# Attention and router loop: norms to ScalarE, tail keys' values to ScalarE and GpSimd, three TensorE steps later

## The chip, the cores and the metric

One core of a Trainium2 chip runs the whole program. The metric is the device time of one execution in microseconds (us). TensorE multiplies matrices, VectorE, ScalarE and GpSimd (POOL in the profile) do element-wise work, SyncE (SP) issues the DMA transfers. Each engine takes its own instructions strictly in order; engines wait for each other by semaphores.

## The reference, cut to what matters

```
x    : 1 x 4096 x 512      context c : 1 x 3202 x 512      (float32)
q = layernorm(x) Wq' + bq;  k = c Wk';  v = c Wv' + bv
x1 = x + softmax(q k' / sqrt(512)) v Wo' + bo
xn = layernorm(x1);  gates = softmax(xn w_router)          16 experts
the two best experts of each row; position of each row within its expert (running count), 512 places per expert
y  = x1 + sum over the two: gate * (silu(xn w_gate) * (xn w_fc)) w_proj
```

## The kernel before, in words

The weights of the attention are folded into the keys (`kT`) and the values (`vv`) by a setup phase. Then `attend` runs over 32 tiles of 128 rows (queries), and `experts` runs the 16 experts with the rows gathered by the table that `attend` wrote. The change touches `attend` alone.

3202 keys are 25 key tiles of 128 (NK) and a **tail** of 2 keys. All products are three half-precision passes (`three_passes`, L41). Scores are computed transposed, keys on the partitions, in 7 chunks of 4 key tiles (the last has one).

In step t of the loop each engine works on several tiles at once. TensorE does `scores` of tile t+1, chunk by chunk, then `times_values` of tile t: 25 tiles k=0 to 24, each three matmuls of 512 columns. Small work of other tiles stands between the value tiles at fixed places: `row_sum(t)` behind k=0, `greatest(t + 1)` (L1234, transposes the per-partition maximum) behind k=3, `spread(t + 1)` (L1240, broadcasts the maximum as m_b) behind k=6, `logits(t - 1)` (L1274, the router's product) behind k=12, and `places(t - 1)` (L1284, the running count) behind k=23.

ScalarE copies each chunk of scores out of PSUM (L898), later takes the exponentials (L909) in three groups and rounds them (L918). VectorE's order in a step is: `residual(t - 1)` (x1, its statistics), the running `maximum` over the 7 chunks of tile t+1 with the norms and halves of tile t-1's rows and tile t+2's query between them, `inverse(t)` of the sums, `shift` (two folds of the maximum that end at L1005, the maximum over partitions, the query's block transposition, m_b's copy L1015, three subtractions L1018), `route(t - 1)` (the two best experts), `low` (the rounded-off rest of the exponentials) and `place(t - 1)` between its second and third part. GpSimd does `deviation` (power -0.5 of the variance), `add_bias(t)` (xb = x + bo, L827), `deviation_q`, `sums(t + 1)` (L858 to L863, adds the exponentials of all key tiles, waits for them group by group), and `scatter(t - 1)` (L844, writes the table). The two tail keys' part of the output is added on VectorE in `residual` (L1044).

The order of SyncE is written out in `step` at L772. It waits for xb of `add_bias(t)` so that x can be loaded anew, and behind that wait come the stores and loads of tile t-1 and of query t+2:

```
if more_x:
    sp.wait_ge(xb_rdy, t + 1)
    load_x(t + 1)
if post:
    store_x1(t - 1)
    store_rows(t - 1)
    store_row_blocks(t - 1)
if more_q:
    load_xq(t + 3)
if post:
    load_row_blocks(t - 1)
if turn_q:
    turn_query(t + 2)
```

`load_row_blocks` brings the transposed rows (`xrT`) that `logits` waits for; it waits until the store before it has landed. `turn_query` does the same for the query `qt` that `scores` waits for.

Of the kernel before, what the change touches and what calls it, by code (L numbers as in the profile page):

```python
# [21 lines left out]
ALU = mybir.AluOpType  # L22
ACT = mybir.ActivationFunctionType
# [571 lines left out]
def attend(nc, v):  # L595
# [24 lines left out]
    with ExitStack() as c_:  # L620
# [13 lines left out]
        p_tail = buf("p_tail", [P, TAIL], F32)  # L634
        p_held = buf("p_held", [P, TAIL], F32)
        sum4 = buf("sum4", [P, CH, P], F32)
# [62 lines left out]
        qb_rdy, qb_out = sem("qb_rdy"), sem("qb_out")  # L699
        rinv_rdy = sem("rinv_rdy")  # L700
        x_ld = sem("x_ld")
# [25 lines left out]
        with nc.Block() as block:  # L727
# [76 lines left out]
            def _(pool):  # L804
# [19 lines left out]
                def add_bias(t):  # L824
                    pool.wait_ge(x_ld, 16 * (t + 1))
                    wait_for(pool, x1_rdy, t)
                    pool.tensor_tensor(xb[:], x_in[:], bo_row[:], ALU.add).then_inc(xb_rdy, 1)  # L827

# [19 lines left out]
                def deviation_q(t):  # L848
                    pool.wait_ge(q_var, t - 1)
                    pool.tensor_tensor(rstd_q[:], var_q[:], nhalf[:], ALU.pow).then_inc(q_rstd, 1)  # L850

# [12 lines left out]

                def step(t, h, post, more, more_q):
                    if post:
                        deviation(t - 1)
                        add_bias(t)
                    if more_q:
                        deviation_q(t + 2)  # L870
                    if more:
                        sums(t + 1, 1 - h)
                    if post:
                        scatter(t - 1)

                add_bias(0)
                sums(0, 0)
                step(0, 0, False, True, True)
                step(1, 1, True, True, True)
                with pool.Fori(1, NT // 2 - 1) as m:  # L880
# [3 lines left out]
                step(NT - 1, 1, True, False, False)  # L884
                deviation(NT - 1)
                scatter(NT - 1)
                pool.wait_ge(scat, 32 * NT)

            @block.scalar
            def _(act):  # L890
# [28 lines left out]

                def rows_high(t):  # L920
                    act.wait_ge(xs_rdy, t + 1)
                    wait_for(act, r_out, 16 * t)
                    wait_for(act, rb_rdy, t)
                    act.activation(row16[:, 0:D], xs2[:], ACT.Copy, scale=XN_S).then_inc(xs_hi, 1)

# [5 lines left out]

                def query_high(t):
                    act.wait_ge(q_xs, t - 1)
                    wait_for(act, qb_rdy, t - 2)
                    act.activation(q16[:, 0:D], xqs[:], ACT.Copy, scale=XN_S).then_inc(q_hi, 1)

                def step(t, h, post, more, more_q, copies=True):
                    for c in range(NCH if more and copies else 0):
                        copied(t + 1, 1 - h, c)
                        if c == 2 and post:  # L940
                            rows_high(t - 1)
                        if c == 4 and more_q:
                            query_high(t + 2)
                    if post and not more:
                        rows_high(t - 1)
                    if more:
                        tail_exp(t + 1)
                        exponentials(t + 1, 1 - h, 0)
                        exponentials(t + 1, 1 - h, 1)
                        high(t + 1, 1 - h, 0)  # L950
                    if more:
                        exponentials(t + 1, 1 - h, 2)
                        high(t + 1, 1 - h, 1)
                    if post:
                        router_sum(t - 1)
                    if more:
                        high(t + 1, 1 - h, 2)
# [32 lines left out]
            def _(dve):  # L990
# [35 lines left out]
                def inverse(t):  # L1026
                    dve.wait_ge(pt_rdy, t + 1)
                    dve.tensor_tensor(rs_v[:], p_tail[:, 0:1], p_tail[:, 1:2], ALU.add)
                    dve.tensor_copy(p_held[:], p_tail[:])
                    dve.drain()  # L1030
# [4 lines left out]
                    dve.drain()  # L1035
                    dve.reciprocal(rinv[:], rs_v[:]).then_inc(rinv_rdy, 1)

                def residual(t):
# [3 lines left out]
                    wait_for(dve, x1_out, 16 * t)  # L1042
                    for i in range(TAIL):
                        dve.scalar_tensor_tensor(out=x1[:], in0=v_tail[:, i, :], scalar=p_held[:, i:i + 1],  # L1044
                                                 in1=x1[:] if i else acc[:], op0=ALU.mult, op1=ALU.add)
                        dve.drain()
                    dve.scalar_tensor_tensor(out=x1[:], in0=x1[:], scalar=rinv[:], in1=xb[:],
                                             op0=ALU.mult, op1=ALU.add).then_inc(x1_rdy, 1)
# [4 lines left out]
                    dve.drain()  # L1053
                    dve.tensor_scalar(var_e[:], mv[:, 1:2], EPS, None, ALU.add).then_inc(mv_rdy, 1)

                def normed(t):
                    dve.wait_ge(rs_rdy, t + 1)
                    dve.tensor_scalar(xs2[:], x1[:], mv[:, 0:1], rstd[:], ALU.subtract, ALU.mult).then_inc(xs_rdy, 1)

                def rows_low(t):  # L1060
                    dve.wait_ge(xs_hi, t + 1)
                    dve.scalar_tensor_tensor(out=row16[:, D:2 * D], in0=xs2[:], scalar=XN_S, in1=row16[:, 0:D],
                                             op0=ALU.mult, op1=ALU.subtract).then_inc(xs_lo, 1)
# [59 lines left out]
                def query(t, c):  # L1123

                    if c == 3:
                        dve.wait_ge(q_ld, 16 * (t - 1))
                        dve.bn_stats(st_q[:], xq[:])
                        dve.drain()
                        dve.bn_aggr(mv_q[:], st_q[:])
                        dve.drain()  # L1130
                        dve.tensor_scalar(var_q[:], mv_q[:, 1:2], EPS, None, ALU.add).then_inc(q_var, 1)
                    if c == 4:
                        dve.wait_ge(q_rstd, t - 1)
                        dve.tensor_scalar(shift_q[:], mv_q[:, 0:1], rstd_q[:], 1.0, ALU.mult, ALU.subtract)
                        dve.drain()
                        dve.tensor_scalar(xqs[:], xq[:], rstd_q[:], shift_q[:], ALU.mult, ALU.subtract).then_inc(q_xs, 1)
                    if c == 5:
# [3 lines left out]

                def step(t, h, post, more, more_q):
                    if post:
                        residual(t - 1)
                    for c in range(NCH if more else 0):
                        maximum(t + 1, 1 - h, c)
                        if c == 2 and post:
                            normed(t - 1)
                            rows_low(t - 1)
                        if c == 3 and post:  # L1150
# [3 lines left out]
                    if not more:  # L1154
                        normed(t - 1)
                        rows_low(t - 1)
# [5 lines left out]
                    if post:  # L1162
                        route(t - 1)
                    if more:
                        low(t + 1, 1 - h, 0)
                        low(t + 1, 1 - h, 1)
                    if post:
                        place(t - 1)
                    if more:
                        low(t + 1, 1 - h, 2)  # L1170

# [14 lines left out]
                for g in range(NG):  # L1186
                    low(1, 1, g)
                step(1, 1, True, True, True)
                with dve.Fori(1, NT // 2 - 1) as m:
                    for h in range(2):  # L1190
                        step(2 * m + h, h, True, True, True)
                step(NT - 2, 0, True, True, False)
                step(NT - 1, 1, True, False, False)
                residual(NT - 1)
                normed(NT - 1)
                rows_low(NT - 1)
# [9 lines left out]
            def _(pe):  # L1206
# [40 lines left out]
                def times_values(t, post, more):  # L1247
                    wait_for(pe, x1_rdy, t)
                    ends = [b - 1 for a, b in groups]
                    for k in range(NK):  # L1250
# [7 lines left out]
                        if k == 0:  # L1258
                            row_sum(t)
                        if more and k == 3:  # L1260
                            greatest(t + 1)
                        if more and k == 6:
                            spread(t + 1)
                        if post and k == (12 if more else 18):
                            logits(t - 1)
                        if post and k == (23 if more else NK - 1):
                            places(t - 1)
# [19 lines left out]

                def step(t, post, more):
                    for c in range(NCH if more else 0):
                        scores(t + 1, c)  # L1290
                    if more:
                        tail_scores(t + 1)
                    times_values(t, post, more)

# [13 lines left out]
                times_values(0, False, True)  # L1308
                step(1, True, True)
                with pe.Fori(2, NT - 2) as t:  # L1310
# [522 lines left out]
```

## Time and profile before

| | us |
|---|---|
| median of 3 runs (1820.82 to 1825.42) | 1821.96 |
| the profiled execution's own time | 1826.18 |
| its span, first to last instruction | 1824.5 |
| TensorE (PE) matmuls busy | 1620.5 (89%) |
| VectorE (DVE) busy | 1253.2 (69%) |
| GpSimd (POOL) busy | 735.4 (40%) |
| ScalarE (ACT) busy | 602.0 (33%) |
| DMA, mean | 85 GB/s |

Busy time counts instructions that work, not waits. Matmuls overlap in the pipeline, so the busy time of TensorE isn't the sum of their durations. The attention loop lies from about 220 to 1460 us of the span, the experts behind it. Clock is the granted TensorE clock as a share of 2.4 GHz; its lower level is 1.2 GHz.

### The profile page before, as it was taken

To read this page: it belongs to the slowest core of one execution; us is meant where nothing else is said; L and a number is where in the kernel's file an instruction comes from. 1 tells how busy PE (TensorE), PEld (TensorE's weight loads), DVE (VectorE), ACT (ScalarE), POOL (GpSimd) and SP (SyncE) were. 2 spreads that over 40 slices of the span, in tenths; PEclk is the share of its full clock that TensorE was granted. 3 is DMA by queue.
4 is the path that set the end of the run, shared out by engine and by line. 5 is a ranking of instruction groups with operands and counts; after the bars stand their busy time and mean duration, and the time that the engine had idled before them with its cause. 6 is when DMAs were issued, how large, how long until landed. Compare 5 with 4: busy or idle time off the path is not lost. (4 is left out here: it accounts for less than half of the span.)

```text
span 1824.5 us, 40730 instructions
## 1 busy us (share of the span) xinstructions
PE 1620.5 (89%) x15565; PEld 1057.9 (58%) x15565; DVE 1253.2 (69%) x2427; ACT 602.0 (33%) x902; POOL 735.4 (40%) x708
## 2 busy tenths in 40 slices
PE   8999989999988999989999889999899459999974
PEld 4444856667766667756677666677566125455530
DVE  4443368788778787787887787877878455555524
ACT  2343332333322332333333223323333024454530
POOL 1100143454433454334544334543345254656640
PEclk9999999999999999999999999999999669999985
DMA  4310113222222222222222222222321257989969
GB/s 150 88 47 6 54 42 65 52 46 46 59 64 56 52 46 46 69 58 57 47 46 59 64 57 51 46 46 68 58 52 31 46 158 188 203 217 219 199 84 369
DMA packets 339922, 155.75 MB, mean 85 GB/s; under 512 B 268642, under 2 KB 285026, under 8 KB 339876
## 3 DMA queue, kind: packets, MB, share of 16 engines
q1 hardware_dynamic: 317424, 111.05, 25.2%
q0 software_dynamic: 16896, 35.42, 10.1%
q10 hardware_dynamic: 5556, 8.66, 1.3%
q8 instruction: 29, 0.48, 0.1%
q14 instruction: 17, 0.14, 0.0%
HBM read 95.04 MB, written 60.06 MB: 85 GB/s over the span
## 5 line engine op out<-in xcount | busy, mean ns | idle before, releaser
L45 PE MATMUL sc<-qt,kT 128*128 128x128 f16 x3100 | 520.8, 219 | 3.4 <-POOL before L821 3.4
L46 PE MATMUL sc<-qt,kT 128*128 128x128 f16 x3100 | 520.9, 219 | 0.0
L47 PE MATMUL sc<-qt,kT 128*128 128x128 f16 x3100 | 520.8, 219 | 0.0
L45 PE MATMUL acc<-vv,pT 128*128 128x512 f16 x800 | 316.6, 396 | 15.2 <-DVE pT L1024 7.8
L47 PE MATMUL acc<-vv,pT 128*128 128x512 f16 x800 | 316.0, 395 | 0.0
L46 PE MATMUL acc<-vv,pT 128*128 128x512 f16 x800 | 315.4, 394 | 0.0
L45 PEld LDWEIGHTS sc<-qt,kT 128*128 128x128 f16 x3100 | 303.3, 98 | 8.8 <-POOL before L821 3.9
L46 PEld LDWEIGHTS sc<-qt,kT 128*128 128x128 f16 x3100 | 303.3, 98 | 2.2
L47 PEld LDWEIGHTS sc<-qt,kT 128*128 128x128 f16 x3100 | 303.3, 98 | 0.0
L858 POOL TENSOR_TENSOR sum<-s_T 128x512 f32<-128x512 f32 x32 | 72.8, 2274 | 400.5 <-ACT s_T L909 400.5
L858 POOL TENSOR_TENSOR sum<-sum,s_T 128x512 f32<-128x512 f32 (+1 forms) x160 | 208.7, 1305 | 31.9 <-issue 17.4
L898 ACT ACTIVATE s_T<-sc 128x512 f32<-128x512 f32 (+1 forms) x224 | 118.2, 545 | 231.9 <-PE sc L47 216.9
L998 DVE TENSOR_TENSOR rm<-rm,s_T 128x512 f32<-128x512 f32 (+1 forms) x160 | 129.8, 811 | 73.2 <-ACT s_T L898 57.9
L909 ACT ACTIVATE s_T<-s_T,e_bias 128x1024 f32<-128x1024 f32 (+1 forms) x96 | 112.8, 1179 | 110.2 <-DVE s_T L1018 110.2
L1473 POOL DMA_INDIRECT y_dram<-o_sb,sidx x64 | 102.4, 1600 | 100.0 <-ACT o_sb L1516 84.4
L47 PEld LDWEIGHTS acc<-vv,pT 128*128 128x128 f16 x800 | 80.7, 101 | 103.3 <-issue 15.3
L45 PEld LDWEIGHTS acc<-vv,pT 128*128 128x128 f16 x800 | 85.7, 107 | 93.7 <-issue 17.6
L1024 DVE TENSOR_TENSOR pT<-s_T,pT 128x1024 f16<-128x1024 f32 (+1 forms) x96 | 127.7, 1354 | 6.1 <-ACT pT L918 6.1
L46 PEld LDWEIGHTS acc<-vv,pT 128*128 128x128 f16 x800 | 80.8, 101 | 80.4 <-issue 11.2
L1018 DVE TENSOR_TENSOR s_T<-s_T,m_b 128x1024 f32<-128x1024 f32 (+1 forms) x96 | 116.2, 1266 | 2.9
L918 ACT ACTIVATE pT<-s_T 128x1024 f16<-128x1024 f32 (+1 forms) x96 | 104.3, 1087 | 27.5 <-PE acc L47 26.6
L1234 PE MATMUL ps_x<-ident,rm 128*128 128x128 f32 x32 | 11.9, 370 | 93.9 <-DVE rm L1005 93.9
(292 smaller groups left out, 2891.6 us busy)
## 6 DMA issues: line engine op xcount, KB each, us to landing
xq<-in_x_dram SPq DMA_DIRECT2D x32, 256.0 KB, 2.9
x_in<-in_x_dram SPq DMA_DIRECT2D x32, 256.0 KB, 2.8
raw_g<-in_L_ffn_w_gate_dram SPq DMA_DIRECT2D x16, 512.0 KB
raw_f<-in_L_ffn_w_fc_dram SPq DMA_DIRECT2D x16, 512.0 KB
raw_p<-in_L_ffn_w_proj_dram SPq DMA_DIRECT2D x16, 512.0 KB, 3.6
y_dram<-x SPq DMA_DIRECT2D x32, 256.0 KB, 2.9
rows_dram<-row SPq DMA_DIRECT2D x32, 256.0 KB, 2.0
blocks_r<-row_bl SPq DMA_DIRECT2D x32, 256.0 KB, 2.0
```

Source lines behind the costliest of these rows:

```text
L45: pe.matmul(out, s_hi, m_hi, start=first, stop=False)
L46: pe.matmul(out, s_hi, m_lo, start=False, stop=False)
L47: return pe.matmul(out, s_lo, m_hi, start=False, stop=last)
L858: pool.tensor_tensor(sum4[:, 0:b - a, :], before_it, s_T[h][:, a:b, :], ALU.add)
L898: act.activation(s_T[h][:, a:b, :].rearrange("p k c -> p (k c)"), sc[c % 3][:, 0:(b - a) * P], ACT.Copy).then_inc(sc_cp, 1)
L909: act.activation(s_T[h][:, a:b, :], s_T[h][:, a:b, :], ACT.Exp, bias=e_bias[:], scale=SM / (XN_S * CTX_S)).then_inc(ex_rdy, 1)
L918: act.activation(pT[:, 0, a:b, :], s_T[h][:, a:b, :], ACT.Copy).then_inc(p_hi, 1)
L998: dve.tensor_tensor(rm[:, 0:b - a, :], so_far, s_T[h][:, a:b, :], ALU.max)
L1018: dve.tensor_tensor(s_T[h][:, a:b, :], s_T[h][:, a:b, :], m_b[:].unsqueeze(1).to_broadcast([P, b - a, P]), ALU.subtract).then_inc(sub_rdy, 1)
L1024: dve.tensor_tensor(pT[:, 1, a:b, :], s_T[h][:, a:b, :], pT[:, 0, a:b, :], ALU.subtract).then_inc(p_lo, 1)
L1234: pe.transpose(ps_x[:, 0:P], rm1[:], ident[:]).then_inc(mx_pe, 1)
L1473: pool.indirect_dma_start(y_dram, bass.IndirectOffsetOnAxis(ap=sidx[:, e, j:j + 1], axis=0), o_sb[:, e % 2, j, :], None, bounds_check=Y_LA ...
```

## The change: what it does

- VectorE's `normed` goes; ScalarE's `rows_high` subtracts the mean (`neg_mean`) and scales by `rstd` in its own copy. The query's norm goes from VectorE to ScalarE's `query_high`, its shift to GpSimd's `deviation_q`.
- `inverse` also multiplies the tail probabilities by the inverse (`p_rel`); ScalarE's new `tail_values` weights the two tail keys' values (`v_rel`); GpSimd's `add_bias` adds both to xb behind x + bo. `add_bias(t)` moves from behind `deviation` to the end of GpSimd's step, behind `sums(t + 1)`. `residual` is left with one operation for x1.
- `greatest` goes from k=3 to k=8, `spread` from k=6 to k=10, `logits` from k=12 to k=16, `places` from k=23 to behind the first chunk of scores of the next step; with it `place` on VectorE and `scatter` on GpSimd are taken a step later.

The order of SyncE has no edit.

```diff
@@ GpSimd
 def add_bias(t):
     pool.wait_ge(x_ld, 16 * (t + 1))
     wait_for(pool, x1_rdy, t)
-    pool.tensor_tensor(xb[:], x_in[:], bo_row[:], ALU.add).then_inc(xb_rdy, 1)
+    pool.tensor_tensor(xb[:], x_in[:], bo_row[:], ALU.add)
+    for i in range(TAIL):
+        pool.drain()
+        pool.wait_ge(vr_rdy, TAIL * t + i + 1)
+        added = pool.tensor_tensor(xb[:], xb[:], v_rel[:, i, :], ALU.add)
+    added.then_inc(xb_rdy, 1)
 def deviation_q(t):
-    pool.tensor_tensor(rstd_q[:], var_q[:], nhalf[:], ALU.pow).then_inc(q_rstd, 1)
+    pool.tensor_tensor(rstd_q[:], var_q[:], nhalf[:], ALU.pow)
+    pool.drain()
+    pool.tensor_tensor(mr_q[:], mv_q[:, 0:1], rstd_q[:], ALU.mult)
+    pool.drain()
+    pool.tensor_tensor(shift_q[:], ones_f[:, 0:1], mr_q[:], ALU.subtract).then_inc(q_rstd, 1)
-def step(t, h, post, more, more_q):
+def step(t, h, post, more, more_q, placed=True):
     if post:
         deviation(t - 1)
-        add_bias(t)
+    if post and placed:
+        scatter(t - 2)
     if more_q:
         deviation_q(t + 2)
     if more:
         sums(t + 1, 1 - h)
-    if post:
-        scatter(t - 1)
+    add_bias(t)
...
@@ ScalarE
 def rows_high(t):
+    act.wait_ge(mv_rdy, t + 1)
+    wait_for(act, rb_rdy, t)
+    act.activation(xs2[:], x1[:], ACT.Identity, bias=neg_mean[:]).then_inc(xs_rdy, 1)
     act.wait_ge(xs_rdy, t + 1)
+    act.wait_ge(rs_rdy, t + 1)
     wait_for(act, r_out, 16 * t)
-    wait_for(act, rb_rdy, t)
-    act.activation(row16[:, 0:D], xs2[:], ACT.Copy, scale=XN_S).then_inc(xs_hi, 1)
+    act.activation(row16[:, 0:D], xs2[:], ACT.Copy, scale=rstd[:]).then_inc(xs_hi, 1)
+def tail_values(t):
+    act.wait_ge(rinv_rdy, t + 1)
+    wait_for(act, xb_rdy, t)
+    for i in range(TAIL):
+        act.activation(v_rel[:, i, :], v_tail[:, i, :], ACT.Copy, scale=p_rel[:, i:i + 1]).then_inc(vr_rdy, 1)
 def query_high(t):
+    act.wait_ge(q_rstd, t - 1)
+    wait_for(act, qb_rdy, t - 2)
+    act.activation(xqs[:], xq[:], ACT.Identity, bias=shift_q[:], scale=rstd_q[:]).then_inc(q_xs, 1)
...
@@ VectorE
 def inverse(t):
-    dve.tensor_copy(p_held[:], p_tail[:])
...
-    dve.reciprocal(rinv[:], rs_v[:]).then_inc(rinv_rdy, 1)
+    dve.reciprocal(rinv[:], rs_v[:])
+    dve.drain()
+    wait_for(dve, vr_rdy, TAIL * t)
+    dve.tensor_scalar(p_rel[:], p_tail[:], rinv[:], None, ALU.mult).then_inc(rinv_rdy, 1)
 def residual(t):
-    for i in range(TAIL):
-        dve.scalar_tensor_tensor(out=x1[:], in0=v_tail[:, i, :], scalar=p_held[:, i:i + 1],
-                                 in1=x1[:] if i else acc[:], op0=ALU.mult, op1=ALU.add)
-        dve.drain()
-    dve.scalar_tensor_tensor(out=x1[:], in0=x1[:], scalar=rinv[:], in1=xb[:],
+    wait_for(dve, xs_rdy, t)
+    dve.scalar_tensor_tensor(out=x1[:], in0=acc[:], scalar=rinv[:], in1=xb[:],
                              op0=ALU.mult, op1=ALU.add).then_inc(x1_rdy, 1)
...
@@ VectorE, step
     maximum(t + 1, 1 - h, c)
+    if c == 1 and post and placed:
+        place(t - 2)
...
-    if post:
-        place(t - 1)
@@ TensorE
-                if more and k == 3:
+                if more and k == 8:
                     greatest(t + 1)
-                if more and k == 6:
+                if more and k == 10:
                     spread(t + 1)
-                if post and k == (12 if more else 18):
+                if post and k == 16:
                     logits(t - 1)
-                if post and k == (23 if more else NK - 1):
+                if post and not more and k == NK - 1:
                     places(t - 1)
...
     scores(t + 1, c)
+    if c == 0 and placed:
+        places(t - 2)
```

## Rows read from the trace of the kernel before

**Rows 1.** Windows (stretch, length, busy us of each engine, TensorE's clock, DMA)
```profile
781.20:819.00 37.80, 34.38 (x403) 25.15 (x404) 31.43 (x63) 12.16 (x19) 17.27 (x17) 1.00 0.25 55
1418.60:1421.10 2.50, 2.50 (x9) 1.11 (x8) 1.48 (x1) 0.25 (x1) 1.91 (x3) 0.51 0.11 36
```

**Rows 2.** TensorE's waits over the span (us in total, times, longest)
```profile
PE ps_x L1234 <- DVE rm L1005: 93.9, 30, 3.5
```

**Rows 3.** Timeline of TensorE (start, us, line, operation, idle before), one step and the tail
```profile
702.94 0.33 PE L1234 MATMUL ps_x<-ident,rm 128*128 128x128 f32 x1 [3.41 <-DVE rm L1005]
704.55 0.63 PE L45 MATMUL acc<-vv,pT 128*128 128x512 f16 x1
704.98 0.63 PE L46 MATMUL acc<-vv,pT 128*128 128x512 f16 x1
...
711.04 0.38 PE L45 MATMUL acc<-vv,pT 128*128 128x512 f16 x1
...
718.85 0.22 PE L45 MATMUL sc<-qt,kT 128*128 128x128 f16 x1
...
1417.31 0.61 PE L45 MATMUL acc<-vv,pT 128*128 128x512 f16 x1 [7.37 <-DVE x L1047]
...
1453.52 0.29 PE L1274 MATMUL ps_m<-w_r,xrT 128*128 128x32 f16 x4 [17.67 <-DMA xrT<-blocks_r]
```

**Rows 4.** VectorE: timeline, and the line of m_b's copy
```profile
244.87 0.29 DVE L1015 COPY m_b<-ps_y 128x128 f32<-128x128 f32 x1 [0.23 <-PE ps_y L1240]
704.01 1.24 DVE L1069 STREAM_TRANSPOSE q_bl<-q 128x1024 f16<-128x1024 f16 x1
706.50 0.29 DVE L1015 COPY m_b<-ps_y 128x128 f32<-128x128 f32 x1 [1.26 <-PE ps_y L1240]
706.89 3.63 DVE L1018 TENSOR_TENSOR s_T<-s_T,m_b 128x1024 f32<-128x1024 f32 x3
...
712.04 1.30 DVE L1075 SCALAR_TENSOR_TENSOR hit<-lg,m,rev 128x16 f32<-128x16 f32 x1
...
727.44 0.69 DVE L998 TENSOR_TENSOR rm<-s_T 128x512 f32<-128x512 f32 x1 [0.18 <-issue]
...
741.39 0.29 DVE L1005 TENSOR_TENSOR rm<-rm 128x128 f32<-128x128 f32 x1
...
1432.78 0.23 DVE L1075 SCALAR_TENSOR_TENSOR hit<-lg,m,rev 128x16 f32<-128x16 f32 x1
...
L1015 DVE COPY m_b<-ps_y x32: 291/292/293, 219.7 to 1398.0; 128x128 f32<-128x128 f32 x32
```

**Rows 5.** Timeline of GpSimd
```profile
232.54 0.72 POOL L860 TENSOR_TENSOR sum<-sum 128x256 f32<-128x256 f32 x1
...
709.37 2.28 POOL L858 TENSOR_TENSOR sum<-s_T 128x512 f32<-128x512 f32 x1 [12.14 <-ACT s_T L909]
712.04 2.67 POOL L858 TENSOR_TENSOR sum<-sum,s_T 128x512 f32<-128x512 f32 x2 [0.39 <-issue]
...
720.94 0.46 POOL L863 TENSOR_TENSOR sum<-sum 128x128 f32<-128x128 f32 x1
...
728.55 1.26 POOL L827 TENSOR_TENSOR xb<-x_in,bo_row 128x512 f32<-128x512 f32 x1
```

**Rows 6.** Waits of SyncE's queue (us in total, times, longest)
```profile
SPq L735 <- POOL xb L827: 572.3, 31, 20.5
```

**Rows 7.** Timeline of ScalarE
```profile
730.99 0.63 ACT L924 ACTIVATE row<-xs 128x512 f16<-128x512 f32 x1 [2.40 <-DVE xs L1058]
```

**Rows 8.** Timeline of SyncE's queue (a row is the issue, not the transfer)
```profile
730.00 0.35 SPq L735 DMA_DIRECT2D x_in<-in_x_dram  x1
730.58 0.37 SPq L739 DMA_DIRECT2D y_dram<-x  x1
...
1446.32 0.33 SPq L753 DMA_DIRECT2D blocks_r<-row_bl  x1
1448.34 2.81 SPq L748 DMA_DIRECT2D xrT<-blocks_r  x4
```

More of the change, by code:

```diff
@@ L634, in attend @@
         p_tail = buf("p_tail", [P, TAIL], F32)
-        p_held = buf("p_held", [P, TAIL], F32)
+        p_rel = buf("p_rel", [P, TAIL], F32)
+        v_rel = buf("v_rel", [P, TAIL, D], F32)
+        neg_mean = buf("neg_mean", [P, 1], F32)
+        mr_q = buf("mr_q", [P, 1], F32)
         sum4 = buf("sum4", [P, CH, P], F32)
@@ L699, in attend @@
         qb_rdy, qb_out = sem("qb_rdy"), sem("qb_out")
-        rinv_rdy = sem("rinv_rdy")
+        rinv_rdy, vr_rdy = sem("rinv_rdy"), sem("vr_rdy")
         x_ld = sem("x_ld")
@@ L872, in step @@
                         sums(t + 1, 1 - h)
-                    if post:
-                        scatter(t - 1)
-                add_bias(0)
+                    add_bias(t)
                 sums(0, 0)
                 step(0, 0, False, True, True)
-                step(1, 1, True, True, True)
+                step(1, 1, True, True, True, False)
                 with pool.Fori(1, NT // 2 - 1) as m:
@@ L885, in _ @@
                 deviation(NT - 1)
+                scatter(NT - 2)
                 scatter(NT - 1)
@@ L932, in query_high @@
                 def query_high(t):
+                    act.wait_ge(q_rstd, t - 1)
+                    wait_for(act, qb_rdy, t - 2)
+                    act.activation(xqs[:], xq[:], ACT.Identity, bias=shift_q[:], scale=rstd_q[:]).then_inc(q_xs, 1)
                     act.wait_ge(q_xs, t - 1)
-                    wait_for(act, qb_rdy, t - 2)
                     act.activation(q16[:, 0:D], xqs[:], ACT.Copy, scale=XN_S).then_inc(q_hi, 1)
@@ L945, in step @@
                         rows_high(t - 1)
+                        tail_values(t)
                     if more:
+                        tail_values(t)
                         tail_exp(t + 1)
@@ L1053, in residual @@
                     dve.drain()
[L1054 to L1058, printed above, removed]
+                    dve.tensor_scalar(neg_mean[:], mv[:, 0:1], -1.0, None, ALU.mult)
+                    dve.tensor_scalar(var_e[:], mv[:, 1:2], EPS, XN_S ** -2, ALU.add, ALU.mult).then_inc(mv_rdy, 1)
                 def rows_low(t):
                     dve.wait_ge(xs_hi, t + 1)
-                    dve.scalar_tensor_tensor(out=row16[:, D:2 * D], in0=xs2[:], scalar=XN_S, in1=row16[:, 0:D],
+                    dve.scalar_tensor_tensor(out=row16[:, D:2 * D], in0=xs2[:], scalar=rstd[:], in1=row16[:, 0:D],
                                              op0=ALU.mult, op1=ALU.subtract).then_inc(xs_lo, 1)
@@ L1125, in query @@
                     if c == 3:
+                        wait_for(dve, q_xs, t - 2)
                         dve.wait_ge(q_ld, 16 * (t - 1))
@@ L1131, in query @@
                         dve.tensor_scalar(var_q[:], mv_q[:, 1:2], EPS, None, ALU.add).then_inc(q_var, 1)
[L1132 to L1136, printed above, removed]
                     if c == 5:
@@ L1140, in query, with step @@
                                                  op0=ALU.mult, op1=ALU.subtract).then_inc(q_lo, 1)
-                def step(t, h, post, more, more_q):
+                def step(t, h, post, more, more_q, placed=True):
                     if post:
@@ L1146, in step @@
                         maximum(t + 1, 1 - h, c)
+                        if c == 1 and post and placed:
+                            place(t - 2)
                         if c == 2 and post:
-                            normed(t - 1)
-                            rows_low(t - 1)
+                                rows_low(t - 1)
                         if c == 3 and post:
@@ L1154, in step @@
                     if not more:
-                        normed(t - 1)
+                        place(t - 2)
                         rows_low(t - 1)
@@ L1163, in step @@
                         route(t - 1)
-                    if more:
-                        low(t + 1, 1 - h, 0)
-                        low(t + 1, 1 - h, 1)
-                    if post:
-                        place(t - 1)
-                    if more:
-                        low(t + 1, 1 - h, 2)
+                    for g in range(NG if more else 0):
+                        low(t + 1, 1 - h, g)
                 dve.wait_ge(wr_hi, 1)
@@ L1187, in _ @@
                     low(1, 1, g)
-                step(1, 1, True, True, True)
+                step(1, 1, True, True, True, False)
                 with dve.Fori(1, NT // 2 - 1) as m:
@@ L1193, in _ @@
                 step(NT - 1, 1, True, False, False)
+                place(NT - 2)
                 residual(NT - 1)
-                normed(NT - 1)
                 rows_low(NT - 1)
@@ L1286, in places, with step @@
                               start=False, stop=True).then_inc(pos_pe, 1)
-                def step(t, post, more):
+                def step(t, post, more, placed=True):
                     for c in range(NCH if more else 0):
                         scores(t + 1, c)
+                        if c == 0 and placed:
+                            places(t - 2)
                     if more:
                         tail_scores(t + 1)
+                    else:
+                        places(t - 2)
                     times_values(t, post, more)
@@ L1308, in _ @@
                 times_values(0, False, True)
-                step(1, True, True)
+                step(1, True, True, False)
                 with pe.Fori(2, NT - 2) as t:
```

## The prediction

> **What bounds the kernel now.** Four views, in this order. The window of one step of the attention phase [rows 1] says how much of it TensorE works: of 37.80 us at clock 1.00 it is busy 34.38. TensorE's waits [rows 2] name the hole: `greatest`, the transpose of the maximum (L1234), waits for VectorE's last maximum (L1005) 30 times, 93.9 us in all. TensorE's timeline [rows 3] shows one: 3.41 us idle at 702.94, then value matmuls about 0.43 us apart (704.55, 704.98) instead of 0.215, the clock's lower level of 1.2 GHz. Last the other engines: VectorE's maximum is late because its queue is full from the subtraction (706.89) on [rows 4], GpSimd idles 12.14 us until the exponentials arrive [rows 5], and **SyncE waits 572.3 us, 31 times, for xb** [rows 6]. That last row costs nothing today; the prediction turns on it.
>
> I measure steps by the start of m_b's copy (L1015), of 32 tiles: tile 1's at 244.87, tile 31's, the last, at 1398.0 [rows 4]. The 30 intervals between average 38.44 us. The step in rows 1, less its idle time, leaves 34.4 us of TensorE work, and the rest of the average is 3.1 of hole (93.9/30) and about 1 of low clock behind it. The work splits into 25 value tiles of 0.65 (711.04 to 718.85 is 12 tiles and a places [rows 3]), 16.2; scores with the tail 17.3; odds 0.8.
>
> **The change, part by part.**
>
> *VectorE loses* two tail additions, `normed`, `shift_q`, `xqs` and the p_held copy: four operations on 512 columns, at 0.69 for an untroubled maximum of that width (727.44 [rows 4]) at most 2.8, the rest 1 us at most; it gains `p_rel`, neg_mean and two drains, 0.5. `place`, some 2 us of small operations, moves behind the second chunk of the next tile's maxima. Between residual and L1005 VectorE is then about 1 us a step shorter; the bounds are 0 and 2; either way it ends nothing once item 6 below holds.
>
> *TensorE.* `greatest` moves from k=3 to k=8, so it is asked for 5 x 0.65 = 3.25 us later, nearly the whole hole. `logits` moves to k=16, `places` into the next step's scores; the matmuls are the same, so nothing is added by themselves.
>
> *ScalarE* gets two norms and two tail products, 4 x 0.63 = 2.5 us a step by its own 512-wide L924, 0.63 [rows 7], with 2.40 us of idle time ahead of that one alone. They hide beside TensorE's scores.
>
> *GpSimd.* `add_bias(t)` was one 1.26 us addition right behind `deviation`, at 728.55 [rows 5]. It is now three additions (one needs ScalarE's products, there long before), and it stands behind `sums(t + 1)`. GpSimd runs in order, so xb is now finished only after the sums of the next tile's exponentials.
>
> *SyncE's program isn't touched, and this is where it hurts.* Its step t begins with the wait for xb of `add_bias(t)`, then loads x, and only then issues `store_x1`, `store_rows`, `store_row_blocks` and `load_row_blocks` of tile t-1, and `turn_query(t + 2)`. Before, 729.81 (xb) is followed at once by 730.00 and 730.58 [rows 5, 8]. After, all of these stand behind `sums(t + 1)`. And TensorE at k=16 of `values(t)` waits in `logits(t - 1)` for the row blocks that this queue loads. No deadlock: the sums need `spread(t + 1)`, which stands at k=10, ahead of it. But the two engines now wait for each other once in every step:
>
> 1. m_b to the end of the sums. First sum from +2.87 to +5.15, next one at +5.54 [rows 4, 5]. The rest took 9.36 us (712.04 to 721.40), partly held up by VectorE, whose `route` was running. Now `route` waits for the same logits, so the sums run alone: four of 1.27 (2.67 for two and the gap of 0.14), the narrow ones 0.46, 0.72 as at 232.54, and 0.46 [rows 5], and six gaps of 0.14: 7.6. End at +13.1.
> 2. Three additions of 1.26 with 0.14 ahead of each: xb at +17.3.
> 3. SyncE: load_x 0.19 later, pitch 0.58, so blocks_r goes out at +1.94 (fourth of the queue). In the tail of the phase it takes 2.02 from that store to the loads and 5.18 from there to the logits (1446.32, 1448.34, 1453.52 [rows 8, 3]). Five transfers of 256 KB now leave in one burst: I add 0.5. Together 9.7: logits start at +27.0.
> 4. TensorE: logits 0.2 and k=17 to 24, 8 x 0.65 = 5.2. It has been idle for 23.8 us (it is done with k=16 at +3.2). Behind an idle stretch of 7.37 us, ended at 1417.31 [rows 3], it ran at 1.2 GHz until 1421.1 (clock 0.51 [rows 1]), half of these 3.8 us lost: 1.9. Sum 7.3.
> 5. Scores 17.3. Their query is there in time: turn_query follows the blocks' issues, some 14.4 behind xb, while TensorE gets there 9.7 + 7.3 = 17.0 behind it.
> 6. Nine value tiles, `greatest`, then m_b, which stands on VectorE behind the query's transpose (704.01 + 1.24 = 705.25, 2.3 behind the matmul at 702.94 [rows 3, 4]): 5.9 + 0.1 + 2.3 = 8.3. The maximum is no wait now: while TensorE does the scores VectorE keeps up with it, and behind the last score come ScalarE's query norm and copies, 0.9, two maxima and the query's low half, 1.7, the inverse, 1.2, and the two folds, 0.8: L1005 is done 4.6 us behind the scores, and k=8 at 5.9.
>
> Sum 27.0 + 7.3 + 17.3 + 8.3 = **59.9 us a step against 38.44**: the wait of 23.8 and its clock for the hole of 3.1 and its clock.
>
> Bounds: item 1 between 12.5 (no gap of 0.39, a little less) and 14.9 (contended as now); item 3 between 8.6 (all at the fastest landings) and 12 (every transfer of the burst queueing); clock between 0 and 3.4. Step 57 to 64.
>
> On item 1 the Trainium skill (SBUF — State Buffer, Who interferes with whom) says that a VectorE instruction with two SBUF inputs and a GpSimd instruction that reads SBUF lock each other out for the whole instruction. The trace agrees: a 16-column L1075 takes 1.30 beside a sum and 0.23 with GpSimd idle [rows 4]. By that rule the sums, now without `route` beside them, are clean as in item 1; were they still contended, 30 x 1.8 would be added, 2534. On item 4 the Trainium skill (TensorE: Matmul & The Clock Gate, Why this matters for your kernels) warns that idle gaps between bursts drop TensorE to its low clock; the trace shows it [rows 1], and without it the sum would be 57 lower.
>
> **The sum.** 29 intervals of 59.9 and the first of 55.5 (no logits in it, but scores(2) wait for a query turned behind xb(1)) are 1792.6, against 30 x 38.44 = 1153.1: +639. The first m_b is +1 (its slot is later). Behind the last m_b the wait comes once more, 23.8 and 1.9, less 2.6 because 14 value tiles are left there and not 18, less about 5 because the last tiles' `route` no longer stands ahead of the residual that TensorE waits 7.37 us for at 1417.31 and deviation(31) goes ahead of a scatter: +18. The expert phase isn't touched. Total +659 on the profiled execution's own 1826.2 (span 1824.5), 2485; the runs' median is 4 lower, so **2480 us**.
>
> **Rivals.**
> *The hole closes (faster).* If nothing needed in a step hung behind xb, the step would be TensorE's 34.35: 1826 - 30 x 4.2 = **1700**. For it: DVE gets shorter and k=8 is 3.25 later, against waits of 3.1 on average and 3.5 at most [rows 2]. Against it: [rows 6], and SyncE's order in the code. It decides only if r_in came without SyncE's wait, or xb were done within about 3 us of m_b; it comes at 17. Chance 0.03.
> *xb only delays the residual.* Then the loop is m_b, sums and adds 17.3, residual and statistics 2.4, maxima and the rest to L1005 about 15 (14.25 before, 727.44 to 741.68 [rows 4]), and 4 to the next m_b: 38.5 to 40, about **1860**, slower by a little, or the same at the low end (0.01 of it). Against it is the same code. 0.03.
> *The burst is slow.* Transfers queue to 12 us, or the query comes after the values end and stalls TensorE again: 62 to 65 a step, **2560 to 2640**. 0.08.
> *The chain is shorter than its rows*: blocks land quickly and the clock is back at once: 56 to 57, **2360 to 2400**. 0.06.
> *Forecast as summed*: 0.80.
>
> Range 2400 to 2560: steps of 57.2 to 62.6. A measurement tells about 0.3% from no change. Slower 0.96, same 0.01, faster 0.03.
>
> **What would show it.** TensorE's waits headed by L1274's logits on the load of xrT, 30 times at 23 to 24 us; L1234 without a wait; SyncE's L735 wait up from 18.5 to near 40 us each, and y_dram, rows_dram, blocks_r and xrT issued in one burst behind it; GpSimd's sums near 7.6 us; clock about 0.5 at the start of each second burst of value matmuls. A step below 45 us, or logits that don't wait, would make this prediction wrong.

## The result and the profile after

| | before | changed |
|---|---|---|
| median, us | 1822.64 | 2513.92 (2511.07 to 2519.73, 4 runs) |
| span of the profiled execution, us | 1824.5 | 2512.5 |
| mean of 30 intervals between two m_b copies, us | 38.44 | 60.9 |

The ratio is 1.380, 95% interval 1.376 to 1.383. The forecast was 2480, range 2400 to 2560.

The page of the changed kernel: TensorE is busy in 66% of the span, VectorE in 40%, and its clock is 0.7 to 0.8 through the whole attention loop.

```profile
span 2512.5 us, 41155 instructions
PE 1659.7 (66%) x15565; PEld 1068.6 (43%) x15565; DVE 1014.6 (40%) x2303; ACT 692.8 (28%) x1028; POOL 746.3 (30%) x832
PEclk9999777777777777777777777887777887699995
```

TensorE's waits in the changed kernel (us in total, times, longest). The wait for the maximum of [rows 2] is gone; the logits' wait for the row blocks stands at the head, 24.1 us a time. The single 20.0 is the query of the first loop step.

```profile
PE ps_m L1287 <- DMA xrT<-blocks_r: 746.5, 31, 24.8
PE sc L45 <- DMA qt<-blocks_q: 20.0, 1, 20.0
```

SyncE's waits in the changed kernel. The wait of [rows 6] grew from 18.5 to 47.2 us a time, where the prediction had near 40.

```profile
SPq L738 <- POOL xb L834: 1461.7, 31, 69.1
SPq L751 <- DMA blocks_r<-row_bl: 83.8, 31, 3.1
```

One step, engine by engine. VectorE first: two m_b copies, 61.50 us apart, and the last maximum (now L1030) between them; the line of all copies below. Compare [rows 4].

```profile
971.95 0.25 DVE L1040 COPY m_b<-ps_y 128x128 f32<-128x128 f32 x1
...
1029.76 0.29 DVE L1030 TENSOR_TENSOR rm<-rm 128x128 f32<-128x128 f32 x1
1031.59 0.29 DVE L1032 TENSOR_REDUCE mx<-ps_x 128x1 f32<-128x130 f32 x1 [1.54 <-PE ps_x L1247]
...
1033.45 0.25 DVE L1040 COPY m_b<-ps_y 128x128 f32<-128x128 f32 x1
...
L1040 DVE COPY m_b<-ps_y x32: 248/252/292, 217.9 to 2071.0; 128x128 f32<-128x128 f32 x32
```

GpSimd in the same step: the sums, from the second on with VectorE idle beside them, then the three additions; compare [rows 5].

```profile
974.78 2.27 POOL L870 TENSOR_TENSOR sum<-s_T 128x512 f32<-128x512 f32 x1 [12.05 <-ACT s_T L921]
977.26 2.67 POOL L870 TENSOR_TENSOR sum<-sum,s_T 128x512 f32<-128x512 f32 x2 [0.20 <-issue]
980.13 3.26 POOL L870 TENSOR_TENSOR sum<-sum,s_T 128x512 f32<-128x512 f32 x3 [0.20 <-issue]
983.54 0.72 POOL L872 TENSOR_TENSOR sum<-sum 128x256 f32<-128x256 f32 x1
984.40 0.46 POOL L875 TENSOR_TENSOR sum<-sum 128x128 f32<-128x128 f32 x1
984.82 1.26 POOL L830 TENSOR_TENSOR xb<-x_in,bo_row 128x512 f32<-128x512 f32 x1
986.29 1.26 POOL L834 TENSOR_TENSOR xb<-xb,v_rel 128x512 f32<-128x512 f32 x1 [0.21 <-issue]
987.76 1.26 POOL L834 TENSOR_TENSOR xb<-xb,v_rel 128x512 f32<-128x512 f32 x1 [0.21 <-issue]
```

SyncE in the same step: 0.19 us behind the end of xb (989.02) the burst begins, all of it ready long before; compare [rows 8].

```profile
989.21 0.35 SPq L738 DMA_DIRECT2D x_in<-in_x_dram  x1
989.79 0.37 SPq L742 DMA_DIRECT2D y_dram<-x  x1
990.47 0.35 SPq L746 DMA_DIRECT2D rows_dram<-row  x1
990.87 0.48 SPq L756 DMA_DIRECT2D blocks_r<-row_bl  x1
991.56 0.35 SPq L735 DMA_DIRECT2D xq<-in_x_dram  x1
994.68 3.10 SPq L751 DMA_DIRECT2D xrT<-blocks_r  x4
997.83 0.67 SPq L765 DMA_DIRECT2D blocks_q<-q_bl  x1
1000.74 3.20 SPq L751 DMA_DIRECT2D qt<-blocks_q  x4
```

TensorE in the same step, and windows of it (busy us of each engine, then the clock): the logits 11.1 us behind xb, then 5.6 us of value matmuls at 1.2 GHz.

```profile
1000.12 0.29 PE L1287 MATMUL ps_m<-w_r,xrT 128*128 128x32 f16 x4 [24.66 <-DMA xrT<-blocks_r]
1000.73 0.63 PE L46 MATMUL acc<-vv,pT 128*128 128x512 f16 x1
...
1006.06 0.38 PE L47 MATMUL acc<-vv,pT 128*128 128x512 f16 x1
```

```profile
1000.20:1005.80 5.60, 5.60 (x21) 2.07 (x22) 4.42 (x15) 0.59 (x3) 0.00 (x0) 0.50 0.50 48
1005.80:1033.00 27.20, 27.20 (x365) 22.16 (x364) 14.56 (x41) 9.21 (x15) 4.69 (x10) 1.00 0.00 0
```

### The profile page after: what moved, and what is told of

It is laid out like the page before. It is cut to its first block and busy times, and to the rows that moved or that the text cites. A ratio compares the mean times of both kernels' runs of the same rounds, so it can differ in the third digit from the quotient of the medians.

```text
span 2512.5 us, 41155 instructions
## 1 busy us (share of the span) xinstructions
PE 1659.7 (66%) x15565; PEld 1068.6 (43%) x15565; DVE 1014.6 (40%) x2303; ACT 692.8 (28%) x1028; POOL 746.3 (30%) x832
## 5 line engine op out<-in xcount | busy, mean ns | idle before, releaser
L1287 PE MATMUL ps_m<-w_r,xrT 128*128 128x32 f16 x128 | 9.2, 192 | 746.5 <-DMA xrT<-blocks_r 746.5
L45 PE MATMUL acc<-vv,pT 128*128 128x512 f16 x800 | 337.0, 421 | 7.7 <-DVE pT L1049 4.3
L46 PE MATMUL acc<-vv,pT 128*128 128x512 f16 x800 | 334.3, 418 | 0.0
L47 PE MATMUL acc<-vv,pT 128*128 128x512 f16 x800 | 332.7, 416 | 0.0
L1287 PEld LDWEIGHTS ps_m<-w_r,xrT 128*128 128x128 f16 x128 | 6.0, 107 | 761.6 <-DMA xrT<-blocks_r 761.3
L839 POOL TENSOR_TENSOR rstdb<-var_eb,nhalf 128x1 f32<-128x1 f32 x32 | 17.6, 551 | 721.8 <-DVE var_eb L1079 721.8
L949 ACT ACTIVATE rex<-lg,negm 128x16 f32<-128x16 f32 x32 | 9.9, 308 | 755.8 <-DVE oh L1101 755.8
L870 POOL TENSOR_TENSOR sum<-sum,s_T 128x512 f32<-128x512 f32 (+1 forms) x160 | 180.5, 1128 | 26.8 <-issue 12.3
L1049 DVE TENSOR_TENSOR pT<-s_T,pT 128x1024 f16<-128x1024 f32 (+1 forms) x96 | 121.3, 1290 | 108.8 <-ACT pT L930 108.8
L1023 DVE TENSOR_TENSOR rm<-rm,s_T 128x512 f32<-128x512 f32 (+1 forms) x160 | 99.9, 624 | 120.4 <-ACT s_T L910 115.0
L47 PEld LDWEIGHTS acc<-vv,pT 128*128 128x128 f16 x800 | 85.0, 106 | 116.7 <-issue 39.1
```

What stands on the lines that cost most here:

```text
L45: pe.matmul(out, s_hi, m_hi, start=first, stop=False)
L46: pe.matmul(out, s_hi, m_lo, start=False, stop=False)
L47: return pe.matmul(out, s_lo, m_hi, start=False, stop=last)
L839: pool.tensor_tensor(rstd[:], var_e[:], nhalf[:], ALU.pow).then_inc(rs_rdy, 1)
L870: pool.tensor_tensor(sum4[:, 0:b - a, :], before_it, s_T[h][:, a:b, :], ALU.add)
L1023: dve.tensor_tensor(rm[:, 0:b - a, :], so_far, s_T[h][:, a:b, :], ALU.max)
```

## The experiments

Two theories stood against each other at first. H: the loss is the hold in SyncE's queue. G: GpSimd's three additions and their lateness cost by themselves, through the residual. A third, P, blames the later places of TensorE's small work. Four kernels separate them; four more measure terms and what was left. e4, e2, e6 and e8 were run once each, the others four times or more.

### e4_before_moved: the move alone, in the kernel before

```diff
     if post:
         deviation(t - 1)
-        add_bias(t)
 ...
         sums(t + 1, 1 - h)
     if post:
+        add_bias(t)
         scatter(t - 1)
```

> The kernel before with one edit: add_bias(t) moved behind sums(t+1) on GpSimd (one addition, nothing else of the change). Theory H: the move alone brings nearly all of the loss: xb at 14.5 us behind m_b, logits 11 behind that, step 57 to 61 us, time 2420 to 2540. Rivals (three additions, ScalarE's norms, the later places do it): the time stays under 1950.

Measured: 2430.33 us in the one run. TensorE's waits of this kernel:

```profile
PE ps_m L1274 <- DMA xrT<-blocks_r: 662.9, 31, 22.0
PE ps_x L1234 <- DVE rm L1005: 31.8, 30, 1.2
```

One addition moved behind the sums brings 608 of the 691 us. The other additions, the norms and the later places are not what makes the loss. The mean step is 57.9 us, 3.0 below the changed kernel's; two additions of 1.26 with the gaps between them (2.9) would fill that, but no run adds them alone.

### e1_sync_order: the changed kernel, SyncE's wait at the end of its step

```diff
-    if more_x:
-        sp.wait_ge(xb_rdy, t + 1)
-        load_x(t + 1)
     if post:
         store_x1(t - 1)
 ...
     if turn_q:
         turn_query(t + 2)
+    if more_x:
+        sp.wait_ge(xb_rdy, t + 1)
+        load_x(t + 1)
```

> The changed kernel with SyncE's order alone edited: the wait for xb and load_x(t+1) stand at the end of SyncE's step, behind turn_query(t+2). Theory H (the loss is the queue hold: stores and block loads of tile t-1 stand behind xb, which stands behind the next tile's sums): TensorE's wait at the logits goes (from 24.5 us a step to under 1), the step falls from 61.3 to 38 to 39.5 us, because xb at 17 to 19 us behind m_b still holds the residual (xb 19 + residual and statistics 2.4 + maxima and folds 15.4 + 2.5 to m_b); time 1790 to 1880 us. Rival G (GpSimd's three additions and their place behind the sums are themselves the loss, through the residual): the step stays above 50 us and the time above 2150. Rival P (the later logits, k=16, and places of the next step are the loss): step unchanged near 61.

Measured: 1910.0 us, ratio to the kernel before 1.049 (1.046 to 1.052). The logits don't wait in the loop any more, and 604 us come back by three lines moved in a queue that only issues transfers. H holds, and P falls. The size was missed: the step is 41.7 us in nearly all intervals (41.4 on average), not 38 to 39.5, and the time is above the range by 30 us. Its waits (VectorE, ScalarE, TensorE):

```profile
DVE x L1071 <- POOL xb L834: 141.2, 29, 7.4
ACT xqs L956 <- POOL shift_q L862: 224.8, 30, 8.1
PE ps_x L1247 <- DVE rm L1030: 153.2, 29, 6.5
```

VectorE waits 4.9 us a step for xb, so the late addition does hold the residual here (a part of G is true); in the changed kernel it waits for xb only once, 7.3 us. One step of this kernel, from m_b to the residual:

```profile
782.44 0.29 DVE L1040 COPY m_b<-ps_y 128x128 f32<-128x128 f32 x1 [1.05 <-PE ps_y L1253]
796.71 1.39 POOL L875 TENSOR_TENSOR sum<-sum 128x128 f32<-128x128 f32 x1
801.02 1.28 POOL L834 TENSOR_TENSOR xb<-xb,v_rel 128x512 f32<-128x512 f32 x1 [0.21 <-issue]
802.57 0.75 DVE L1071 SCALAR_TENSOR_TENSOR x<-acc,rinv,xb 128x512 f32<-128x512 f32 x1 [4.79 <-POOL xb L834]
```

The sums end 15.7 us behind m_b and not 12.9, because the logits are in time again and VectorE's `route` and `low` stand beside them; so the residual starts at 20.1. Then come 2.3 to the first of the next maxima, 15.8 from there to the end of L1030, and 3.6 to the next m_b. VectorE lost work in that stretch, but it stands 4.0 us a step for ScalarE's copy of score chunk 5, which comes behind the query's norm; that norm now goes from VectorE over GpSimd and ScalarE back to VectorE. TensorE waits 5.3 for the maximum. This is the prediction's rival "xb only delays the residual", which had put the time at 1860.

### e2_add_before_sums: the changed kernel, add_bias ahead of the sums

```diff
+    add_bias(t)
     if more:
         sums(t + 1, 1 - h)
-    add_bias(t)
```

> The changed kernel with GpSimd's order alone edited: add_bias(t) stands ahead of sums(t+1) and behind deviation_q(t+2); SyncE's order as in the change. Theory H: xb is ready about 1 to 3 us ahead of m_b instead of 17 behind, the burst on SyncE takes its 11 us from there, so the logits still wait, but 4 to 7 us instead of 24.5; step 39 to 42.5 us, time 1840 to 1950. Rival G (three additions on GpSimd cost by themselves): step above 50.

Measured: 1954.13 us in the one run, 4 above the range. The wait at the logits is 6.7 us a step, where 4 to 7 were expected:

```profile
PE ps_m L1287 <- DMA xrT<-blocks_r: 208.8, 31, 14.7
```

The three additions stay, in the same number and size, and 560 us come back. G falls as the main cause.

### e3_both: both orders mended

> Both edits together: add_bias(t) ahead of sums(t+1) on GpSimd, load_x(t+1) and its wait for xb at the end of SyncE's step. Theory H: nothing is held any more; logits don't wait, the transpose of the maximum waits under 1 us, step 34.4 to 36 us, bound by TensorE's own 34.4; time 1700 to 1770, faster than the kernel before. Rival: VectorE's loop or ScalarE's norms bind; step 37 to 39, time 1780 to 1840, no better than the kernel before.

Measured: 1738.5 us (1737.43 to 1739.47), ratio 0.954 (0.952 to 0.956): faster than the kernel before. The logits don't wait in the loop; the transpose of the maximum does, 1.6 us a step where under 1 was expected:

```profile
PE ps_x L1247 <- DVE rm L1030: 45.0, 29, 3.0
```

The step is 35.8 us. Against e1_sync_order, add_bias ahead of the sums is worth 171.5 us, which is what its lateness costs by itself once SyncE holds nothing. The rest of the change (norms on ScalarE, tail on GpSimd, later places), together with SyncE's new order, is worth 84 us against the kernel before; no run puts that order into the kernel before, so the two aren't separated. Where do the last 1.6 come from? The timelines of GpSimd, ScalarE and VectorE in one step of this kernel:

```profile
770.75 0.98 POOL L852 DMA_INDIRECT tbl_dram<-tok,idx  x1 [0.30 <-issue]
771.75 0.59 POOL L858 TENSOR_TENSOR rstd_q<-var_q,nhalf 128x1 f32<-128x1 f32 x1
773.42 0.19 POOL L862 TENSOR_TENSOR shift_q<-ones_f,mr_q 128x1 f32<-128x1 f32 x1
```

```profile
773.64 0.82 ACT L956 ACTIVATE xqs<-xq,shift_q,rstd_q 128x512 f32<-128x512 f32 x1 [4.71 <-POOL shift_q L862]
774.49 0.63 ACT L958 ACTIVATE q<-xqs 128x512 f16<-128x512 f32 x1
775.03 0.74 ACT L910 ACTIVATE s_T<-sc 128x512 f32<-128x512 f32 x2
```

```profile
775.64 0.69 DVE L1023 TENSOR_TENSOR rm<-rm,s_T 128x512 f32<-128x512 f32 x1 [4.03 <-ACT s_T L910]
```

The query's variance stands behind the scatter on GpSimd, ScalarE's norm behind that, the copy of score chunk 5 behind the norm in ScalarE's order, and the maximum behind the copy.

### e5_query_aside: that chain taken off the copies' way

```diff
-    if c == 4 and more_q:
+    if c == 6 and more_q:
         query_high(t + 2)
 ... VectorE: the query's low half moves from behind chunk 5 to here, ahead of query_blocks
     if more_q:
+        dve.wait_ge(q_hi, t)
+        dve.scalar_tensor_tensor(out=q16[:, D:2 * D], ...).then_inc(q_lo, 1)
+        dve.drain()
         query_blocks(t + 1)
```

> e3_both with the query's norm taken off the way of the score copies: ScalarE's query_high behind its last copy (chunk 6, not 4), VectorE's low half of the query ahead of query_blocks instead of behind chunk 5. In e3_both VectorE stood 4.0 us a step for ScalarE's copy of chunk 5, which stood behind the query's norm, which stood behind GpSimd's scatter; the transpose of the maximum still waited 1.6 us. Theory Q (that chain makes the 1.6): L1005's successor is ready 2 to 4 us earlier, the wait goes, the step falls from 35.78 to 34.3 to 34.9 us; time 1695 to 1720. Rival L (VectorE's loop as a whole is as long as the step, the wait for the copy only stands where slack is): step stays at 35.5 to 36, time 1730 to 1745.

Measured: 1714.32 us (1712.9 to 1716.44), ratio **0.940** (0.938 to 0.942), in the range. The wait for the maximum is gone, the steps are 34.9 us; a window of 600 us of the loop shows TensorE busy in 99% of it at clock 1.00:

```profile
600.00:1200.00 600.00, 591.97 (x6905) 432.72 (x6904) 492.64 (x1012) 257.01 (x397) 373.07 (x362) 1.00 0.29 60
```

Theory Q holds, L falls. What is left above 34.4 is mostly `places`, waiting 0.6 us in 25 steps for `route`.

### b1_later_only: only the later transpose, in the kernel before

```diff
-    if more and k == 3:
+    if more and k == 8:
         greatest(t + 1)
-    if more and k == 6:
+    if more and k == 10:
         spread(t + 1)
```

> The kernel before with the transpose of the maximum at k=8 and spread at k=10, nothing else of the change. Theory L' (VectorE's own loop, with no slack over a step, sets the hole; TensorE's place for the transpose only decides where the wait is shown): the wait moves from TensorE's place, time 1800 to 1825, within 1% of before. Rival S (the hole is only the distance from the scores to L1005, as the working of the change had it: 3.25 us later closes a hole of 3.1): step 34.5 to 35.5, time 1700 to 1740.

Measured: 1815.12 us (10 runs), ratio 0.997 (0.994 to 1.000), mean interval 37.9 us against 38.4. The wait didn't go, it moved to `places`:

```profile
PE ps_m L1284 <- DVE oh L1080: 87.8, 31, 3.1
```

93.9 us before [rows 2], 87.8 here: VectorE's own loop, with its round trips to ScalarE, is longer than TensorE's 34.4, and where TensorE asks for its result only decides which line is shown waiting. The trace supports it: in the step from 697.89 to 735.31 VectorE stands 2.5 us for ScalarE and only 0.4 for TensorE, at the transposed maximum, so a later `places` would not shorten that step either. No run moves all four places alone.

### e6_blocks_first and e8_logits_last: two terms of the chain

In e6_blocks_first SyncE still waits for xb, then stores the row blocks, x1 and rows, loads the row blocks, and only then loads x and xq and turns the query.

> The changed kernel with SyncE still waiting for xb first, but then the row blocks' store first, x1 and rows behind it, the four loads of row blocks, and only then load_x, load_xq and turn_query. Theory H with the burst: from xb to the logits 7.4 us (0.2 to the issue, 2.0 to the landing, 5.2 to the logits) instead of 11.0, the step falls by about as much, 61.3 to 57 to 58.5; time 2400 to 2435. Rival (the 11.0 is not made by the queue's order but by loads that are slow whenever they follow a wait): unchanged, over 2490.

Measured: 2419.61 us in the one run, step 57.8, logits 7.3 us behind xb in the step shown and 7.1 to 8.2 over the loop. Store to loads took 2.1 us here (952.70 to 954.79) and 3.8 in the changed kernel (990.87 to 994.68):

```profile
952.70 0.33 SPq L756 DMA_DIRECT2D blocks_r<-row_bl  x1
953.28 0.35 SPq L742 DMA_DIRECT2D y_dram<-x  x1
953.95 0.34 SPq L746 DMA_DIRECT2D rows_dram<-row  x1
954.79 2.75 SPq L751 DMA_DIRECT2D xrT<-blocks_r  x4
```

In e8_logits_last the changed kernel has `logits` behind the last value tile.

> The changed kernel with logits behind the last value tile (k=24) instead of k=16. The eight value tiles (5.2 us, and 2.8 of low clock) then stand ahead of the wait, not behind it. Theory H with the second arm of the hold: the query of the next scores lands 34.0 us behind m_b and takes the wait's place; the scores start at about 34 instead of 36.3 and run at the low clock at first, so step 60 to 62.5, time 2475 to 2545. Rival (only the row blocks are held, the query isn't): scores start at 28.5, step 55 to 57, time 2330 to 2390.

Measured: 2525.93 us in the one run, step 61.4. The wait split in two, 19.2 and 6.0 us a step, so the query is held by the queue as well and the later place gains nothing:

```profile
PE ps_m L1287 <- DMA xrT<-blocks_r: 595.8, 31, 20.8
PE sc L45 <- DMA qt<-blocks_q: 179.9, 30, 20.1
```

## Why the prediction was right, and where its sizes were off

The mechanism is as forecast: SyncE's untouched order holds the row blocks behind an xb that the edit on GpSimd made late, and TensorE closes the circle. e4, e1 and e2 show each link by making or breaking it alone. By the prediction's own items, for the step from 971.95, which is 61.5 us long:

- Items 1 and 2, xb at +17.3: measured 17.07. The sums ended 12.9 us behind m_b. e3_both, where `route` and `low` stand beside them again, needs 15.6 to the same point, so the term that could have been contended was rightly left clean.
- Item 3, xb to the logits, 9.7: measured 11.1. **Mis-sized**: 0.5 was allowed for the burst, and the store of the row blocks, fourth of five transfers of 256 KB, took 3.8 to land against 2.0 (3.5 to 4.1 over the loop); that is 1.3 more than allowed. e6_blocks_first, where it leaves first, gets 2.1 and the mean step falls by 3.3.
- Item 4, the clock, 1.9: TensorE ran 5.6 us at the low level in this step, half of it lost, 2.8. Also mis-sized. The prediction took it from a single stretch behind 7.4 us of idleness; the loop's idleness is 24.6.
- Item 5, the query not late: right, 20.0 us of wait in all, in the one step that has no logits ahead (forecast as the short first interval, 55.5; measured 55.4). e8_logits_last shows it was close behind.
- Items 5 and 6, scores and nine tiles to m_b, 17.3 + 8.3 = 25.6: from the logits at 1000.12 to the next m_b at 1033.45 are 33.3, less 0.2, 5.2 and 2.8 are 25.1. L1030 ends 3.4 us ahead of m_b, so the maximum is no wait, as said.
- The sum: 29 intervals average 61.1 against 59.9, +35 us. The first m_b came 1.4 us earlier than before, not 1 later, and the tail is +15 against +18, together -5. The profiled execution and the median of the runs, taken 4 apart, were equal. That is the distance from 2480 to 2514.

Three readings beside the sum didn't hold. The prediction let the later transpose close "nearly the whole hole" by its 3.25 us; b1_later_only shows it closes next to none of it. What closes it in e3_both is, as far as these runs go, VectorE's relief (no run has that alone), and in e5_query_aside the query's chain. And the rival that "xb only delays the residual" was priced at 1860; e1_sync_order, which is that case, takes 1910. The step that was mis-sized is its first term: it had the residual 17.3 us behind m_b, the time of clean sums, but with the logits in time `route` and `low` are beside the sums again and it is 20.1; that is 2.8 of the 3.0 us between 38.7, the sum of its terms, and 41.7. The stretch of the maxima came out at 15.8 against about 15, since the wait behind the query's norm, which was in no term, took up what VectorE had lost. Last, SyncE's wait was to rise to near 40 us, which is in no sum: a step of 61.5 less the 14.7 from the burst's start to the end of its last issue (989.21 to 1003.94) leaves 46.8, and 47.2 is the mean.

## What to carry to other kernels

When an instruction that signals is moved later in its engine's order, walk through every queue that waits for that signal, and list all that stands behind the wait there: here an addition that cost nothing where it stood held a whole burst of stores and loads, with the row blocks that TensorE needed in the same step. Put a wait that only recycles a buffer at the end of its queue's step. A hole in front of a late result is closed by shortening the loop that makes the result, when that loop is the longer one, as here; asking later only moved the wait to another line. And when a wait is taken out, price anew the instructions that will run beside each other again: here that was 2.8 us a step.

## What the runs showed that I had not expected

- The 256 KB store of the row blocks takes nearly twice as long to land as the fourth of a burst: 3.8 us against 2.0, the figure of e6_blocks_first and of the tail, though the loop as a whole moves less than before (35 GB/s between 300 and 2050 us, 54 between 300 and 1380 in the kernel before).
- TensorE's low level after the resume lasted 5.6 us in the step shown (clock 0.50), against 3.8 behind the idle stretch of 7.4 in [rows 3]; in the 600 us of e5_query_aside with TensorE busy 99% the clock stayed at 1.00.
- `route` and `low` beside GpSimd's sums cost GpSimd 2.7 us a step (the sums end 15.6 us behind m_b in e3_both, 12.9 in the changed kernel), and yet the kernels in which they overlap are the fast ones. The last two sums, beside `low` in e3_both, took 1.52 and 1.39 against 0.72 and 0.46.
- ScalarE's norm of 512 columns with two per-partition operands takes 0.82 us (L956 above), the copy with fixed numbers 0.63 (L958), where the prediction had 0.63 for all four. The Trainium skill (ScalarE: Activation LUTs, What ACT_TABLE_LOAD costs) adds about 93 ns for each such operand; the trace agrees with 0.19 for two. It hid beside the scores in the changed kernel, and stood in the chain of e3_both.
